# GpSimd off the expert weights until the tile plan is made, expert 0's low parts on DVE, full rows in the last down block

## What was changed

GpSimd now waits for `plan_ready` before its first weight arithmetic (the DMA issues for expert 1 still go ahead of it). The low parts of expert 0 are computed on DVE, right after the plan, from the high parts that ScalarE makes. The computation of `back_row`, needed only by the final gather, moves from behind the plan to the last round of tiles. The six down-projection blocks of an expert are handled as one piece: the last one, 48 rows of weights, is padded to 128 rows with zeros once, so each split has two parts instead of three. The first row tile is loaded without a wait for expert 0; TensorE waits for the low parts instead. Expert 2's load is issued behind expert 1's split.

```diff
@@ -298,7 +298,8 @@
                           L0_ffn_Wd[e, 0:FULL, :].rearrange("(t p) d -> p t d", p=P)).then_inc(loaded, 16)
             eng.dma_start(w[0:FR, WD + (NF - 1) * D:WE], L0_ffn_Wd[e, FULL:F, :]).then_inc(loaded, 16)
         EXPERT_LOADED = 4 * 16
-        EXPERT_PARTS = 3
+        EXPERT_HALVES = (slice(WG, WD), slice(WD, WE))
+        EXPERT_PARTS = len(EXPERT_HALVES)
 
 
         weights_loaded, biases_loaded = sem("weights_loaded"), sem("biases_loaded")
@@ -455,7 +456,8 @@
                 nc.gpsimd.memset(bias_rows[:].bitcast(F32), 0.0)
                 for parts in (q_parts, k_parts, xq_parts, xk_parts):
                     nc.gpsimd.memset(parts[:, :, 3, :].bitcast(F32), 0.0).then_inc(parts_cleared, 1)
-                pool.wait_ge(parts_cleared, 4)
+                nc.gpsimd.memset(raw_expert[:, RAW - 1, WE - D:WE], 0.0).then_inc(parts_cleared, 1)
+                pool.wait_ge(parts_cleared, 5)
                 nc.gpsimd.memset(xk_parts[:, :, 3, 0:1].bitcast(F32), 1.0)
                 nc.gpsimd.memset(v_comp[:, :, DH:MW], 0.0)
                 nc.gpsimd.memset(xv[:, :, DH + 1:MW], 0.0)
@@ -1570,29 +1572,32 @@
                 nc.gpsimd.affine_select(out=up_to[:], in_=up_to[:], compare_op=ALU.is_ge, fill=0.0, base=0,
                                         pattern=[[1, E], [-1, E]], channel_multiplier=0).then_inc(plan_const, 1)
 
+                for n in range(RAW - 1):
+                    nc.gpsimd.memset(raw_expert[:, n, WE - D:WE], 0.0).then_inc(parts_cleared, 1)
+                pool.wait_ge(parts_cleared, 4 + RAW)
                 for e in range(1, RAW):
                     expert_loads(pool, e, experts_loaded[e])
-                for e in range(E):
+                pool.wait_ge(plan_ready, 1)
+                for e in range(1, E):
                     slot = e % SLOTS
                     if e >= SLOTS:
-                        if e == SLOTS:
-                            pool.wait_ge(plan_ready, 1)
                         tiles = pool.value_load(ends1[0:1, e - SLOTS:e - SLOTS + 1], min_val=1, max_val=MAX_TILES + 1)
                     pool.wait_ge(experts_loaded[e % RAW], (e // RAW + 1) * EXPERT_LOADED)
                     if e >= SLOTS:
                         pool.wait_ge(y_ps, tiles)
                     w = raw_expert[:, (RAW - 1 - e) % RAW, :]
-                    parts = ((slice(0, P), slice(WG, WD)), (slice(0, P), slice(WD, WE - D)), (slice(0, FR), slice(WE - D, WE)))
-                    for rows, part in parts:
-                        if e == 0:
-                            continue
-                        nc.gpsimd.tensor_scalar(expert_hi[rows, slot, part], w[rows, part], 1.0, 0.0, ALU.mult, ALU.add
+                    for part in EXPERT_HALVES:
+                        nc.gpsimd.tensor_scalar(expert_hi[:, slot, part], w[:, part], 1.0, 0.0, ALU.mult, ALU.add
                                                 ).then_inc(expert_hi_ready, 1)
-                    for n, (rows, part) in enumerate(parts):
-                        pool.wait_ge(expert_hi_ready, e * len(parts) + n + 1)
-                        nc.gpsimd.tensor_tensor(expert_lo[rows, slot, part], w[rows, part],
-                                                expert_hi[rows, slot, part].bitcast(F32), ALU.subtract
+                    if e == 1:
+                        pool.wait_ge(expert_ready, EXPERT_PARTS)
+                    for n, part in enumerate(EXPERT_HALVES):
+                        pool.wait_ge(expert_hi_ready, (e - 1) * EXPERT_PARTS + n + 1)
+                        nc.gpsimd.tensor_tensor(expert_lo[:, slot, part], w[:, part],
+                                                expert_hi[:, slot, part].bitcast(F32), ALU.subtract
                                                 ).then_inc(expert_ready, 1)
+                    if e == 1:
+                        expert_loads(pool, RAW, experts_loaded[0])
                     if e + RAW < E:
                         pool.wait_ge(expert_ready, (e + 1) * EXPERT_PARTS)
                         expert_loads(pool, e + RAW, experts_loaded[e % RAW])
@@ -1624,11 +1629,12 @@
             def _(sp):
                 sp.wait_ge(plan_ready, 1)
 
-                def load(i, r):
+                def load(i, r, first=False):
 
                     row = planned(sp, PLAN_READ, i, E * REGION - P)
-                    expert = planned(sp, PLAN_E, i, E - 1)
-                    sp.wait_ge(expert_ready, (expert + 1) * EXPERT_PARTS)
+                    if not first:
+                        expert = planned(sp, PLAN_E, i, E - 1)
+                        sp.wait_ge(expert_ready, (expert + 1) * EXPERT_PARTS)
                     sp.dma_start(xg[r][:], slots_x[bass.ds(row, P), :]).then_inc(xg_loaded[r], 16)
 
                 def tile(i, r, more):
@@ -1639,7 +1645,7 @@
                     sp.dma_start(slots_y[bass.ds(i * P, P), :], yg[r][:]).then_inc(y_stored[r], 16)
 
                 for r in range(RING):
-                    load(r, r)
+                    load(r, r, r == 0)
                 with sp.Fori(0, ROUNDS - 1) as n:
                     for r in range(RING):
                         tile(n * RING + r, r, True)
@@ -1662,9 +1668,8 @@
             def _(act):
 
                 act.wait_ge(experts_loaded[0], EXPERT_LOADED)
-                for rows, part in ((slice(0, P), slice(WG, WD)), (slice(0, P), slice(WD, WE - D)),
-                                   (slice(0, FR), slice(WE - D, WE))):
-                    nc.scalar.copy(expert_hi[rows, 0, part], raw_expert[rows, RAW - 1, part]).then_inc(expert_hi_ready, 1)
+                for part in EXPERT_HALVES:
+                    nc.scalar.copy(expert_hi[:, 0, part], raw_expert[:, RAW - 1, part]).then_inc(weights_hi, 1)
 
                 def input_tile(i):
                     act.wait_ge(xgT_ps, i + 1)
@@ -1732,19 +1737,25 @@
                 V.tensor_scalar(ends1[:], ends[:], 1.0, None, ALU.add).then_inc(y_ps, 1)
                 V.tensor_copy(plan[:], plan_f[:]).then_inc(plan_ready, 1)
 
-                then_step(V.tensor_tensor(shift[:], ends[:], n_tiles[:], ALU.subtract))
-                then_step(V.scalar_tensor_tensor(out=shift[:], in0=shift[:], scalar=float(P), in1=region_start[:],
-                                                 op0=ALU.mult, op1=ALU.subtract))
-                V.tensor_copy(shift_step[:, 0:1], shift[:, 0:1])
-                then_step(V.tensor_tensor(shift_step[:, 1:E], shift[:, 1:E], shift[:, 0:E - 1], ALU.subtract))
-                rows = route_row[:].rearrange("p t k -> p (t k)")
-                then_step(V.tensor_tensor(in_region[:], rows.unsqueeze(2).to_broadcast([P, NT * TOPK, E]),
-                                          region_start[:].unsqueeze(1).to_broadcast([P, NT * TOPK, E]), ALU.is_ge))
-                then_step(V.tensor_tensor(shifts[:], in_region[:],
-                                          shift_step[:].unsqueeze(1).to_broadcast([P, NT * TOPK, E]), ALU.mult))
-                then_step(V.tensor_reduce(shift_of[:], shifts[:], AX.X, ALU.add))
-                V.tensor_tensor(back_row[:].rearrange("p t k -> p (t k)"), rows, shift_of[:], ALU.add
-                                ).then_inc(back_row_ready, 1)
+                for n, part in enumerate(EXPERT_HALVES):
+                    dve.wait_ge(weights_hi, len(split) + n + 1)
+                    V.tensor_tensor(expert_lo[:, 0, part], raw_expert[:, RAW - 1, part],
+                                    expert_hi[:, 0, part].bitcast(F32), ALU.subtract).then_inc(expert_ready, 1)
+
+                def back_rows():
+                    then_step(V.tensor_tensor(shift[:], ends[:], n_tiles[:], ALU.subtract))
+                    then_step(V.scalar_tensor_tensor(out=shift[:], in0=shift[:], scalar=float(P), in1=region_start[:],
+                                                     op0=ALU.mult, op1=ALU.subtract))
+                    V.tensor_copy(shift_step[:, 0:1], shift[:, 0:1])
+                    then_step(V.tensor_tensor(shift_step[:, 1:E], shift[:, 1:E], shift[:, 0:E - 1], ALU.subtract))
+                    rows = route_row[:].rearrange("p t k -> p (t k)")
+                    then_step(V.tensor_tensor(in_region[:], rows.unsqueeze(2).to_broadcast([P, NT * TOPK, E]),
+                                              region_start[:].unsqueeze(1).to_broadcast([P, NT * TOPK, E]), ALU.is_ge))
+                    then_step(V.tensor_tensor(shifts[:], in_region[:],
+                                              shift_step[:].unsqueeze(1).to_broadcast([P, NT * TOPK, E]), ALU.mult))
+                    then_step(V.tensor_reduce(shift_of[:], shifts[:], AX.X, ALU.add))
+                    V.tensor_tensor(back_row[:].rearrange("p t k -> p (t k)"), rows, shift_of[:], ALU.add
+                                    ).then_inc(back_row_ready, 1)
 
                 def input_tile(i):
                     dve.wait_ge(xgT_hi_ready, i + 1)
@@ -1797,7 +1808,8 @@
                         tile(n * RING + r, r, n, 2)
```

(14 more changed lines are left out.)

## The computation

```python
def layer(x, ctx, ...):          # x: 8 x 256 x 256, ctx: 8 x 256 x 128, all float32
    x = layernorm(x + flow_attention_causal(x, Wq, bq, Wk, bk, Wv, bv, Wo, bo))   # 16 heads of 16
    x = layernorm(x + cross_attention(x, ctx, ctx, ...))                          # 16 heads of 16
    return layernorm(x + moe(x, Ws, bs, Wg, Wu, Wd))

def moe(x, Ws, bs, Wg, Wu, Wd):
    D, F, E, K = (256, 688, 8, 2)
    xt = x.reshape(-1, d)                                    # 2048 tokens
    logits = xt @ Ws + bs
    topk_w, topk_idx = jax.lax.top_k(logits, K)
    topk_w = jax.nn.softmax(topk_w, axis=-1)
    combine = jnp.sum(jax.nn.one_hot(topk_idx, E, dtype=xt.dtype) * topk_w[..., None], axis=1)
    g = jnp.einsum('td,edf->tef', xt, Wg)
    u = jnp.einsum('td,edf->tef', xt, Wu)
    h = jax.nn.silu(g) * u
    y = jnp.einsum('tef,efd->ted', h, Wd)
    return jnp.einsum('ted,te->td', y, combine)
```

## The kernel as it stood

| | |
|---|---|
| median of 3 runs | 994.14 us (991.85 to 994.59) |
| profiled execution, time | 990.37 us |
| profiled execution, span | 988.4 us |
| PE busy | 794.5 us (80%) |
| DVE busy | 586.2 us (59%) |
| ACT busy | 326.4 us (33%) |
| POOL busy | 242.5 us (25%) |
| L1593 on POOL, low parts | x24, 77.5 us busy |
| L1874 on PE, chain share | 11% of the span |

### Its profile

One profiled execution on the slowest core, in us unless ns is written; L12 is line 12 of the kernel. 1 busy time (PEld: TensorE's weight loads), 2 busy tenths in 40 slices (PEclk: granted clock), 3 DMA queues, 4 the chain that ended last, 5 costly groups with the idle time before them and its releaser, 6 DMA issues. The chain is left out here.

```text
span 988.4 us, 17224 instructions
## 1 busy us (share of the span) xinstructions
PE 794.5 (80%) x5646; PEld 662.0 (67%) x5647; DVE 586.2 (59%) x1144; ACT 326.4 (33%) x573; POOL 242.5 (25%) x219
## 2 busy tenths in 40 slices
PE   2678999999999999999987720699999999999400
PEld 1657586786886867868766310599999999999400
DVE  4558577677776877868765229544444444444275
ACT  3316454363544544455423310122222222222000
POOL 4001011011101111011110139967437000000285
PEclk9789896988969979799696855799999999999855
DMA  7950000000000000000000014443301111110264
GB/s 257 408 208 12 1 18 23 17 12 34 16 11 23 14 33 5 22 26 0 33 1 12 22 51 152 167 149 123 117 32 37 37 32 32 37 37 27 64 170 122
DMA packets 39503, 64.16 MB, mean 65 GB/s; under 512 B 4640, under 2 KB 24752, under 8 KB 39472
## 3 DMA queue, kind: packets, MB, share of 16 engines
q1 hardware_dynamic: 31024, 36.22, 10.6%
q0 software_dynamic: 7040, 25.30, 7.9%
q10 hardware_dynamic: 1408, 2.23, 0.6%
HBM read 33.33 MB, written 30.28 MB: 64 GB/s over the span
## 5 line engine op out<-in xcount | busy, mean ns | idle before, releaser
L1757 DVE SCALAR_TENSOR_TENSOR gated<-tanh_g,gate_ps 128x688 f32<-128x688 f32 x39 | 34.0, 871 | 97.5 <-ACT tanh_g L1675 97.5
L503 POOL DMA_INDIRECT slots_x<-x,pos x32 | 32.3, 1008 | 219.3 <-DVE pos L1005 212.0
L1675 ACT ACTIVATE tanh_g<-gate_ps 128x688 f32<-128x688 f32 x39 | 29.1, 747 | 171.8 <-PE gate_ps L1841 171.8
L1593 POOL TENSOR_TENSOR expert_lo<-raw_expert,expert_hi 128x2752 fp32r<-128x2752 f32 (+2 forms) x24 | 77.5, 3255 | 0.0
L1614 POOL DMA_INDIRECT back<-slots_y,back_row x32 | 31.1, 972 | 177.5 <-DMA slots_y<-yg 169.7
L634 ACT ACTIVATE probs<-gate_ps 128x512 f32<-128x512 f32 x64 | 38.3, 598 | 90.2 <-PE up_ps L1336 88.2
L1874 PE MATMUL bank<-expert_hi,hiddenT_hi 128*128 x234 | 66.3, 312 | 1.1 <-ACT hiddenT_hi L1679 1.1
L484 POOL TENSOR_TENSOR rstd<-vare,minus_half 128x2 f32<-128x2 f32 x8 | 5.8, 719 | 240.3 <-DVE vare L877 240.3
L852 DVE TENSOR_TENSOR masked<-mid_ps,mask 128x384 f32<-128x384 f32 x64 | 35.6, 557 | 47.2 <-PE bank L1232 44.7
L1874 PE MATMUL bank<-expert_lo,hiddenT_hi 128*128 x234 | 58.9, 281 | 0.0
L1841 PE MATMUL gate_ps<-expert_hi,xgT_hi 128*128 x156 | 54.7, 351 | 2.4 <-ACT xgT_hi L1671 1.3
(11 more groups left out here) (354 smaller groups left out, 2486.5 us busy)
## 6 DMA issues: line engine op xcount, KB each, us to landing
slots_x<-zeros SPq DMA_DIRECT2D x8, 2048.0 KB, 18.6
raw_expert<-in_L_ffn_Wg_dram POOLq DMA_DIRECT2D x8, 688.0 KB, 4.7
raw_expert<-in_L_ffn_Wu_dram POOLq DMA_DIRECT2D x8, 688.0 KB, 5.7
raw_expert<-in_L_ffn_Wd_dram POOLq DMA_DIRECT2D x8, 640.0 KB, 6.8
xg<-slots_x SPq DMA_DIRECT2D x39, 128.0 KB, 2.0
slots_y<-yg SPq DMA_DIRECT2D x39, 128.0 KB, 1.7
x_in<-in_x_dram SPq DMA_DIRECT2D x8, 256.0 KB, 2.7
x_dram<-x ACTq DMA_DIRECT2D x8, 256.0 KB, 2.0
```

What stands on the lines that cost most here:

```text
L503: nc.gpsimd.indirect_dma_start(out=slots_x, out_offset=bass.IndirectOffsetOnAxis(ap=pos[:, i, k:k + 1], axis=0), in_=x2[:, i, :], in_offse ...
L1593: nc.gpsimd.tensor_tensor(expert_lo[rows, slot, part], w[rows, part], expert_hi[rows, slot, part].bitcast(F32), ALU.subtract).then_inc(exp ...
L1675: nc.scalar.activation(tanh_g[:], gate_ps[:, :, 0:HF], ACT.Tanh, scale=0.5).then_inc(tanh_g_ready, 1)
L1757: V.scalar_tensor_tensor(out=gated[:], in0=tanh_g[:], scalar=1.0, in1=gate_ps[:, :, 0:HF], op0=ALU.add, op1=ALU.mult).then_inc(gated_ready, 1)
```

## On the chip

Faster: a run takes 5.5% less time than it did.

The changed kernel takes 939.89 us (median of 4 runs, 934.1 to 943.86) against 993.0 us for the kernel before (median of 4, 989.64 to 994.59): a ratio of 0.945, 95% interval 0.9419 to 0.9481. The profiled execution took 934.1 us, its span is 932.2 us. That is 53 us less, where 21.5 us less was forecast.

The account below looks back on a forecast made before the run. One chain was taken to set the end: plan on DVE, first row tile by DMA, first gate product. 22.9 - 1.9 = 21, plus 0.5 for the shorter first load, made 21.5 us off 994.1: 972.6 us, range 969 to 977.

Parts of the forecast that it names:

- the 128-row block costs TensorE nothing I can see: TensorE's down projection: padding the last block from 48 to 128 rows was given no cost and no gain.
- three stretched steps of the plan: DVE's plan, L1719, L1731, L1732: held up by GpSimd's arithmetic; each should cost at most 0.48, saving 22.4 to 23.4 us.
- The part of the gain given back: Ahead of the first gate product: GpSimd's expert 1 high parts may hold DVE up again, up to 2 to 4 us.
- 0.5 won for the first load: First row tile's DMA at the start: the shorter first load adds 0.5 us to the gain.
- TensorE as idle until the first gate product: TensorE idle until 626.92 us, so a shift of the first gate product should carry through to the end undiminished.
- That the kernel would be faster: Whole kernel: faster at chance 0.95, same 0.03, slower 0.02.
- the strongest way to the other side: DVE's plan: stretches are not GpSimd's doing and stay, low parts add 4 to 5 us, 998 us; slower had chance 0.02.
- the range: Whole kernel's time: 969 to 977 us around the predicted 972.6 us.

## Afterwards

### Why the prediction was right about the plan and wrong about the sum

**Main cause of the outcome.** The change saves 53 us, from 993.0 to 939.9 us, in two halves of about equal size. One was foreseen, with 21.5 us for it: the opening, from the start of the second block to the first gate product, is 25.6 us shorter in the traces. The other was taken as zero: the 39 tiles are 27.1 us shorter, because the last down-projection block now has 128 rows. With only that block's matmuls put back to 48 rows the kernel took 967.7 us, and its tile stage 301.2 us, against 300.7 in the kernel before and 273.7 in the changed one.

**The step that failed: "the 128-row block costs TensorE nothing I can see".** The forecast asked only what the extra rows would cost, and put the term at nothing; it did not ask what 48 rows cost already, and that was 27 us. The kernel before showed it in rows that were not read: among the matmuls of the down projection, 0.12 us apart, those at the short block stand 0.21 to 0.22 apart. Its timeline of TensorE (PEld is the load of the stationary operand; start us, us):

```profile
806.73 0.19 PEld L1874 LDWEIGHTS bank<-expert_lo,hiddenT_hi 128*128 128x128 f32 x1
806.85 0.28 PE L1874 MATMUL bank<-expert_lo,hiddenT_hi 128*128 x1
807.06 0.18 PEld L1874 LDWEIGHTS bank<-expert_hi,hiddenT_hi 48*128 48x128 f32 x1
807.06 0.38 PE L1874 MATMUL bank<-expert_hi,hiddenT_hi 48*128 x1
807.17 0.19 PEld L1874 LDWEIGHTS bank<-expert_lo,hiddenT_hi 48*128 48x128 f32 x1
807.28 0.28 PE L1874 MATMUL bank<-expert_lo,hiddenT_hi 48*128 x1
807.49 0.97 PEld L1874 LDWEIGHTS bank<-expert_hi,hiddenT_lo 128*128 128x128 f32 x6
```

The weight load of 806.73 leads its matmul by 0.12 us; those of 807.06 and 807.49, at a change of row count, lead theirs by nothing. Compare the changed kernel at the same place:

```profile
756.83 0.79 PEld L1889 LDWEIGHTS bank<-expert_hi,hiddenT_lo 128*128 128x128 f32 x6
756.95 0.88 PE L1889 MATMUL bank<-expert_hi,hiddenT_lo 128*128 x6
```

A tile had four such changes (into and out of the short block in the high pass, and again in the low pass), and a tile took 7.59 us in the steady part against 6.81 in the changed kernel: 0.78 us, or 0.19 for each change, and 30 us over 39 tiles. The stage as a whole gave 27.1 us; the other 3 are lost in the changed kernel's first eight tiles, which took 57.8 us and not 54.5.

**It is the change of row count, not the short matmul.** With the three 48-row matmuls of a tile put one behind the other, so that two changes were left of four, the period was 7.19 us and the kernel took 951.4 us: half of the cost went with half of the changes, and the number of short matmuls was the same. With 64 rows a tile took 7.59 us as with 48; with 96 rows the tile stage lasted 272.1 us, as with 128. It is not the clock either: the granted clock was 1.00, so 2.4 GHz, from 640 to 900 us in the kernel before and from 620 to 870 us in the changed one, and the 12 matmuls of the up product took 1.90 and 1.89 us. The Trainium skill, "TensorEngine Tiling (Array Packing)", Key Properties, says that a change of tiling mode drains TensorE, and lists row tiles of 64 and of 32 beside the full 128 rows; the runs fit that, if a block of 48 or 64 rows takes the 64-row tiles and one of 96 the full array, which no trace names. They put 0.19 us on one change.

**The plan: right, in its size too.** The forecast took three stretched steps of the plan (9.52, 4.06 and 10.27 us) as DVE held up by GpSimd's arithmetic and set each to at most 0.48 us, the length of its unstretched neighbour of the largest shape: 22.4 to 23.4 us off. From the start of the block to the end of the plan it measured 29.9 us before and 6.9 after, so 23.0. GpSimd's arithmetic is shown as the cause for one hold: with expert 0's low parts back on GpSimd, a plan step of 0.20 us took 9.06 while GpSimd made them, and the opening lasted 25.2 us. It was another step than in the kernel before, so the hold does not belong to one step. The other two holds did not come back in that run; that they have the same cause is read from their ends in the trace of the kernel before: the one of 10.27 us ended at 618.77 us, when the second of the three instructions of GpSimd's low parts did, and the one of 4.06 us is shown below. The Trainium skill, "SBUF — State Buffer", Who interferes with whom, says that a DVE instruction with two SBUF inputs contends with a GpSimd instruction that reads SBUF, and that the one that comes second is blocked until the first is through; the hold of 9.06 us, released as GpSimd's 9.37 us ended, agrees on who waits. It also outlasted the first of the two GpSimd instructions that make up the 9.37 us, which ended some 3.4 us earlier.

**The part of the gain given back: it did not come.** The forecast took off 1.9 us, out of up to 2 to 4, for GpSimd's next arithmetic (expert 1's high parts) holding up DVE as it makes expert 0's low parts. GpSimd was still waiting for expert 1's weights and began 3.4 us after the plan, when DVE had 1.2 us of its 4.68 left; it was GpSimd that came second, with 4.96 us for its high parts where they had taken 4.13. From the plan's end to the first gate product it was 5.5 us instead of 8.0, a gain of 2.6 where the sum had a net loss of 1.4 (1.9 lost, 0.5 won for the first load): 4 us of the miss. Of the 2.6 us, 0.6 are the earlier issue of the first row tile's load and 1.9 its transfer, 2.51 us instead of 4.44. The transfer was slower the nearer expert weight loads were issued to it: 2.3 to 2.6 us in the six kernels in which the last such issue lay some 3.5 us back; 4.44 in the kernel before, where expert 3's load was issued at the same time (619.8 to 622.7 us, the tile's at 620.56); 6.53 with the low parts back on GpSimd, where expert 2's load was issued from 607.4 to 610.3 us, the tile's at 610.03. The load order was not changed by itself, so this is a reading and not a test. (The forecast also read TensorE as idle until the first gate product at 626.92 us; it had transposed the first row tile at 625.14, which changes nothing in the sum.)

**The wait that gives the change its name did nothing.** Without GpSimd's wait for the plan the kernel took 939.4 us (one run) and the opening 12.4 us, as with it. What frees DVE is that GpSimd, without expert 0's low parts, has no weights to work on until expert 1's have landed, 3.4 us after the plan.

**What stays open.** With expert 0's low parts back on GpSimd, its old order of work with them, and the rest of the change in place, one step was held and not three. In the kernel before, the second held step began while GpSimd was issuing DMAs, 1.4 us ahead of its next arithmetic by the records (GpSimd's spans are rough). A fourth step, of the `back_row` work behind the plan, was caught in the same way:

```profile
604.40 4.06 DVE L1731 TENSOR_TENSOR plan_f<-plan_f,wraps 128x39 f32<-128x39 f32 x1
...
605.82 4.13 POOL L1589 TENSOR_SCALAR expert_hi<-raw_expert 128x2752 fp32r<-128x2752 f32 x3
...
621.36 3.98 DVE L1746 TENSOR_TENSOR back_row<-route_row,shift_of 128x32 int32<-128x32 f32 x1
...
622.75 4.08 POOL L1589 TENSOR_SCALAR expert_hi<-raw_expert 128x2752 fp32r<-128x2752 f32 x3
```

Both began 1.4 us ahead of GpSimd's high parts and ended within 0.2 us of the end of the first of these three instructions (2.50 us long). In the run with the low parts back on GpSimd, eight steps went through unhindered while GpSimd issued DMAs; the last of them with two inputs began 1.8 us ahead of the next arithmetic. So a lead shorter by 0.4 us may be what caught the plan, but nothing varied it by itself.

So of the 25.6 us at the start, 12.9 are those that came back in that run: 8.9 in the plan, by the one hold, and 4.0 behind it, where the row tile's transfer took 6.53 us. The other 12.7 (14.1 in the plan, less 1.4 behind it) came with the other edits to the opening, and which of them moved the plan out of the way was not tried. That the kernel would be faster was right; that the stretches have another cause and stay, which the forecast named as the strongest way to the other side, was wrong; and the time fell far below the range, because the tiles' 27 us were not in the sum.

### What to carry to other kernels

In a long stream of matmuls on TensorE, read the starts of the weight loads and matmuls one by one once: a remainder block of 48 or 64 rows between 128-row blocks cost 0.19 us at each change of row count, four times a tile, and padding the operands with zeros removed it for a handful of memsets. Where padding is not possible, putting the short blocks next to each other saves changes: it halved them here, for half of the gain (951.4 us, against 967.7 with four changes a tile and 939.9 with none). And in a chain of short DVE steps beside GpSimd arithmetic on SBUF tiles, compare steps of one shape: one that takes 9.5 us where its neighbour takes 0.48 is held, and the time comes back when the work leaves GpSimd.

### What the runs showed of the hardware that was not expected

- A change between 48 or 64 rows and 128 rows in successive matmuls (128 columns of stationary operand, 256 moving, granted clock 1.00) costs 0.19 us, a quarter of the 0.78 us a tile: the weight load, otherwise 0.12 us ahead of its matmul, begins with it. Between 96 and 128 rows no such cost showed (2.15 us for the 18 matmuls, as with 128).
- The cost of entering the short blocks is spread over two matmuls: starts 0.21 and 0.22 us behind the one before, then 0.12 again, as the run with three of them in a row shows (755.11, 755.33, 755.45 us).
- GpSimd's arithmetic can hold DVE for far longer than one instruction: a step of 0.17 us took 10.27 in the kernel before, until about the end of the second of the three instructions that make GpSimd's low parts.
- The same GpSimd low parts held the plan once in one arrangement and three times in another: 15.8 us against 29.9. A two-input DVE step that began 1.4 us ahead of GpSimd's recorded start was held twice (4.06 and 3.98 us), one that began 1.8 us ahead was not; that the lead decides was not tested.
- The first row tile's transfer, 128 KB, took 2.3 to 2.6 us in six kernels, 4.44 and 6.53 us in two: longer where an expert's weight load was issued with it or just ahead.
